# Four-layer attention and mixture-of-experts stack: SiLU gate split into sigmoid and product, logits of batch 0 before its projection, an earlier wait for the router's read

## The diff under test

There are four edits. In layers 0 to 2 ACT computes a sigmoid of the gate into `xn` and DVE multiplies it into `g_out`. In layer 3 ACT computes the sigmoid of each batch and POOL does the product. In layers 1 and 3 PE does the logits of batch 0 and the turn of batch 2 before the projection of batch 0. In layer 3 PE waits for `route_read` before attention's first step, where it used to wait before step 2.

```diff
             turn(0)
             turn(1)
+            logits(0)
+            turn(2)
             project_batch_tensor(pe, run, 0)
-            turn(2)
-            logits(0)
             turn(3)
...
         def gate_scalar(act, layer):
 
             act.wait_ge(mix_ready, layer + 1)
-            act.activation(g_out[:, :, :], g_out[:, :, :], ACT.Silu).then_inc(mix_sigmoid, 1)
+            act.activation(xn[:, :, :], g_out[:, :, :], ACT.Sigmoid).then_inc(mix_sigmoid, 1)
 
         def gate_silu_vector(dve, step, layer):
             dve.wait_ge(mix_sigmoid, layer + 1)
+            step(dve.tensor_tensor(g_out[:, :, :], g_out[:, :, :], xn[:, :, :], ALU.mult))
...
             for st in steps:
-                if run == 1 and st.t == 2:
-                    pe.wait_ge(route_read, 2)
                 for n in range(NF):
...
         def experts3_gate_scalar(act, b):
             act.wait_ge(f3_reduced, BT * b + BT)
-            act.activation(g_out[:, BT * b:BT * b + BT, :], g_out[:, BT * b:BT * b + BT, :], ACT.Silu).then_inc(f3_silu, 1)
+            act.activation(xn[:, BT * b:BT * b + BT, :], g_out[:, BT * b:BT * b + BT, :], ACT.Sigmoid).then_inc(mix_sigmoid, 1)
+
+        def experts3_gate_gpsimd(pool):
+            for b in range(BATCH):
+                tiles = slice(BT * b, BT * b + BT)
+
+                pool.wait_ge(mix_sigmoid, 3 + b + 1)
+                pool.tensor_tensor(g_out[:, tiles, :], g_out[:, tiles, :], xn[:, tiles, :], ALU.mult).then_inc(f3_silu, 1)
...
             attend_gpsimd(pool, 1, range(GROUPS + 3), iter(()), [0] * (GROUPS + 3))
+            experts3_gate_gpsimd(pool)
...
             pe.wait_ge(at_qk, 6)
+            pe.wait_ge(route_read, 2)
             attend_tensor(pe, 1, all_steps(pe, 1))
```

## What the kernel has to compute

```python
x = L0_attn_X                      # (4, 512, 128) f32
for layer in range(4):
    xn = layernorm(x)
    s = mixer[layer](xn)           # retention, causal attention, 3 minGRU passes, causal attention
    g = silu(experts[layer](xn))   # top 1 with a capacity; top 2 of 8; top 2 of 16 + shared; top 2 of 8
    x = x + s * g
```

## Baseline

| | |
|---|---|
| time, median of 3 runs | 965.53 us (964.48 to 968.42) |
| profiled execution | 965.53 us, span 963.8 us |
| PE busy | 748.3 us (78%) |
| DVE busy | 621.6 us (64%) |
| ACT busy | 443.0 us (46%) |
| POOL busy | 303.6 us (31%) |
| chain that ended last | PE 57%, DVE 22%, ACT 6%, issue 5%, DMA 4%, POOL 3% |
| layer 3: projection of batch 0 starts on PE | 735.20 us |
| layer 3: first score matmul on PE | 761.61 us |
| layer 3: first row maximum on DVE | 764.19 us |

### Profiler output for the unedited kernel

How to read it: one execution, slowest core, us unless ns; L and a number is a source line. 1 busy time by engine, 2 the same in 40 slices (tenths; PEclk the granted TensorE clock), 3 DMA queues, 4 the chain that set the end, 5 groups by cost and what they waited for, 6 DMA issues and landing times.

```text
span 963.8 us, 17643 instructions
## 1 busy us (share of the span) xinstructions
PE 748.3 (78%) x6120; PEld 498.8 (52%) x6121; DVE 621.6 (64%) x1087; ACT 443.0 (46%) x961; POOL 303.6 (31%) x450
## 2 busy tenths in 40 slices
PE   4769787716489999999976449986946689999984
PEld 3337554414245799755545325873744355555432
DVE  3622456697968544488654673436487978888588
ACT  3312223243137757467755151635435157777653
POOL 3422255541754000256301374157702111111000
PEclk9979989956659999899985689987676779999998
DMA  9954000001743123133150012521700932221001
GB/s 332 333 173 142 28 17 14 14 16 66 203 150 100 36 79 82 39 89 90 43 121 1 14 42 77 154 74 46 202 5 18 259 101 62 59 59 40 1 1 44
DMA packets 73464, 82.52 MB, mean 86 GB/s; under 512 B 11200, under 2 KB 57024, under 8 KB 73152
## 3 DMA queue, kind: packets, MB, share of 16 engines
q1 hardware_dynamic: 65888, 64.22, 23.2%
q0 software_dynamic: 7520, 17.58, 6.1%
HBM read 47.30 MB, written 34.08 MB: 84 GB/s over the span
## 4 chain that ended last, share of the span: by engine, by line
PE 57%; DVE 22%; ACT 6%; issue 5%; DMA 4%; POOL 3%; SPq 2%; ACTq 0%; DVEq 0%; POOLq 0%
PE banks L1411 8%; PE banks L1364 6%; PE banks L1336 4%; PE banks L1743 4%; PE banks L1750 3%; PE banks L903 2%; PE banks L385 2%; PE banks L1386 2%; PE banks L2255 2%; PE banks L1884 2%; PE banks L1877 2%; PE banks L2053 2%; POOL rows_in L816 2%; SPq L1192 2%; DVE arena L1943 2%
## 5 line engine op out<-in xcount | busy, mean ns | idle before, releaser
L1526 DVE TENSOR_REDUCE arena<-banks 128x1 f32<-128x384 f32 (+3 forms) x352 | 205.7, 636 | 49.0 <-PE banks L1344 46.0
L1622 ACT ACTIVATE arena<-banks 128x512 f32<-128x512 f32 x320 | 177.1, 598 | 90.1 <-PE banks L1386 80.5
L1336 PE MATMUL banks<-arena 56*128 56x384 bf16 (+3 forms) x512 | 136.1, 330 | 22.0 <-DMA arena<-k_rows 19.9
L1364 PE MATMUL banks<-arena 56*128 56x384 bf16 (+3 forms) x512 | 122.8, 311 | 12.6 <-ACT arena L1622 4.3
L816 POOL DMA_INDIRECT rows_in<-xn,slots x80 | 84.4, 1055 | 79.0 <-DVE slots L768 40.0
L1341 PE MATMUL banks<-masks 64*128 64x128 bf16 (+2 forms) x352 | 93.0, 264 | 0.0
L1411 PE MATMUL banks<-arena 128*18 128x512 f32 (+3 forms) x1024 | 89.6, 445 | 0.0
L827 POOL DMA_INDIRECT arena<-rows_out,slots x80 | 80.5, 1007 | 23.6 <-issue 21.8
L1386 PE MATMUL banks<-masks 64*128 64x256 bf16 (+1 forms) x320 | 81.5, 255 | 0.0
L1364 PEld LDWEIGHTS banks<-arena 56*128 56x128 bf16 x512 | 42.2, 95 | 73.2 <-ACT arena L1622 48.8
L1344 PE MATMUL banks<-masks 64*128 64x64 bf16 (+2 forms) x352 | 75.7, 215 | 0.0
(11 more groups left out here) (290 smaller groups left out, 1641.5 us busy)
## 6 DMA issues: line engine op xcount, KB each, us to landing
arena<-q_rows SPq DMA_DIRECT2D x32, 224.0 KB
arena<-k_rows SPq DMA_DIRECT2D x32, 224.0 KB
rows_out<-arena POOLq DMA_DIRECT2D x22, 256.0 KB, 2.8
arena<-in_L_ffn_W SPq DMA_DIRECT2D x16, 256.0 KB, 3.1
rows_in<-zeros SPq DMA_DIRECT2D x1, 3072.0 KB, 18.1
q_rows<-arena SPq DMA_DIRECT2D x8, 384.0 KB, 5.6
k_rows<-arena SPq DMA_DIRECT2D x8, 384.0 KB, 5.9
arena<-rows_in SPq DMA_DIRECT2D x12, 256.0 KB, 3.2
```

The source lines that it names most:

```text
L1336: pe.matmul(banks[:, bank, g * length:(g + 1) * length], stack_q[rows_at, h, qt * P:(qt + 1) * P], stack_k[rows_at, h, 0:length], start=(g ...
L1364: pe.matmul(banks[:, bank, col:col + SEQ - kt * P], stack_k[rows_at, h, kt * P:(kt + 1) * P], stack_q[rows_at, h, kt * P:SEQ], start=start ...
L1526: dve.tensor_reduce(neg_max[:, st.t % 2, first:first + heads, qt], banks[:, bank, 0:heads * length].rearrange("p (g l) -> p g l", g=heads) ...
L1622: act.activation(to, scores, ACT.Exp).then_inc(at_exp, 1)
```

## Forecast, written ahead of the run

The prediction took the unoverlapped hand-overs between layers, one batch of 512 tokens at a time, as the bound. It summed 2.3 + 1.0 + 2.2 + 1.8 + 1.1 = 8.4 us to 974 us, range 969.5 to 978.5.

## On the chip

Change in run time: +0.62%.

The changed kernel takes 970.98 us (median of 20 runs, 965.47 to 977.09); the kernel before, timed beside it, takes 964.87 us (20 runs, 960.74 to 968.42). The ratio is 1.0062 with a 95% interval of 1.0045 to 1.0080, so the change costs 6.0 us (4.3 to 7.7). The profiled execution has a span of 969.5 us, 5.7 more than before.

A forecast was written before the change was run, and what follows sets the result against it.

The forecast's parts named there:

- five terms: Gate products in layers 0 and 2 (2.3, 1.0), PE order in layers 1 and 3 (2.2, 1.8), router wait (1.1): 8.4 us.
- The order: Layers 1 and 3: projection 0 stands behind logits 0 and the turn of batch 2; +2.2 and +1.8 us.
- PE would be at its high clock more often: Layer 1: by projection 0's later start PE is more often at high clock, shortening the projection by 1 to 2 us.
- The products: DVE's 2.29 us gate product: +2.3 in layer 0, 0 in layer 1 (fits before the mix), 1.0 left in layer 2.
- every delay in a hand-over goes into the end: Between layers nothing overlaps the chain from batch 0's gate to the first scores, so a delay there reaches the end.
- Layer 3's product on POOL: Layer 3: POOL multiplies 128x512 with 4.7 us of room before the last mix multiply; 0 us.
- The earlier wait for the router's read: Layer 3: PE's scores wait for DVE's splits and logits copy; DVE's first maximum moves from 764.19 to about 765.2, +1.1 us.
- the first fill: Layer 3: after DVE's splits and logits copy, PE needs 1.6 us for it before DVE's first maximum.
- The strongest way to the other side: Early high clock and DMA round trips absorb both projection delays; gates leave about 3.3 us, wait nothing: 968.5 us; within 0.5%: 0.15.

## Review

### Why the prediction was right in direction and wrong in several terms

The forecast was 974 us, 8.4 us over before, from five terms. The change costs 6.0 us (4.3 to 7.7) and takes 970.98 us.

**The main cause is the new order on PE.** With that edit alone in the kernel before, the time rose by 6.7 us (ratio 1.0070, 1.0044 to 1.0095), as much as with all four edits. Each time PE now does the logits of batch 0 and the turn of batch 2 before the projection of batch 0, on which the whole next attention hangs, and DVE idles meanwhile (7.28 us in layer 3 against 4.03). In ten profiles, five with each order, the stretch from the mix to DVE's first read of the projection grew by 2.5 us in layer 1 and by 3.0 us in layer 3. The delay is in the changed kernel too, but its net price there is smaller: with the old order put back and all else kept, the changed kernel took 968.97 us, +4.1 over before, 1.9 us less than the changed kernel's +6.0 (an estimate, 3.1 either way).

**The order, forecast 2.2 + 1.8 us: right mechanism, too small.** The rows price it directly: 1.72 us for the logits, 1.12 for the turn, 0.19 of waiting. The prediction put the projection 3.0 us later and took 1 to 2 us off again, on the ground that PE would be at its high clock more often when the projection began. That step failed. (Its own arithmetic slips there too: 3.0 less 1 to 2 is 1 to 2, and it entered 2.2 for layer 1.) The four wide matmuls of the projection took 2.91 us in layer 1 (3.02 before) and 3.62 us in layer 3 (3.62 before). Over the ten profiles the layer 1 mean is 3.2 us with the new order and 3.5 with the old. The two terms measure 5.5 us and not 4.0.

**The products, forecast 2.3 in layer 0, 0 in layer 1, 1.0 in layer 2: right where they stand, not seen at the end.** In layer 0 the first mix multiply starts 2.1 us later (over nine profiles, 207.4 us on average with the products and 205.2 without). In layer 2 a 2.28 us product stands where DVE had idled 1.28, so 1.0 is left. But alone they cost 2.5 us (-0.2 to 5.3), and beside the new order they cost less than nothing: added to the new order alone they took the time from +6.7 to +4.2 us, and with SiLU put back in layers 0 to 2 of the changed kernel it rose from +6.0 to +8.1. Each of these two differences is within its noise (3.4 either way); they agree with each other.

**The step that failed for all terms: that every delay in a hand-over goes into the end.** The prediction added its delays up and let nothing give time back. In the profiled pair the stretches between mixes and projections can be added up exactly. Longer are the start up to layer 0's mix (2.0 us), the hand-over into layer 1 (3.1), the stretch from layer 1's mix to layer 2's (0.9), the hand-over into layer 3 (2.8) and the last mix (1.1), together 9.9. Shorter are layer 1's attention (1.2), its output projection (2.7; from the first to the last mix multiply 12.93 against 10.27) and layer 3's attention (0.3), together 4.2. The difference is the 5.7 us between the two spans. The output projection ran at 1.2 GHz throughout before and partly at 2.4 GHz after.

How far that holds beyond one pair of profiles is shown in part. The projection's short form showed in three of the five profiles with the products and in none of the five without; one profile for each kernel could be chance, but the clocks of all runs point the same way. The mean granted clock is 0.857 with the order alone (11 runs) and 0.856 in the changed kernel with SiLU back in layers 0 to 2 (9 runs); with order and products together it is 0.865 (12 runs), and in the changed kernel 0.863 (30 runs). Within one kernel, 0.01 of clock goes with 3.5 to 6.4 us, so the difference would be worth some 2.5 to 5 us, an estimate. It can account for products that cost nothing beside the new order. How much of the missing 3.7 us it is stays open, since the kernel before has nearly the changed kernel's mean clock (0.862 in 71 runs); why the two parts together go with a higher clock stays open too.

Chance in each execution comes on top: the same kernel before ranged over 11.8 us in 34 runs, from 957.53 us at a granted clock of 0.874 to 969.36 at 0.856. The Trainium skill, "TensorE: Matmul & The Clock Gate", part 1, says that the gate's window runs freely and does not start with the kernel, so that the place of the rise varies. That range fits with it and does not prove it. Added delay of DVE of 5.3 us in layer 0 cost 3.7 us (0.8 to 6.5), which decides nothing.

**Layer 3's product on POOL, forecast 0: wrong.** The prediction asked whether the product would be ready in time, and it is, with 4 us to spare. It did not ask what DVE does meanwhile. The last product overlaps a DVE multiply that reads two tensors from SBUF, which takes 1.75 us instead of 0.69. The last stretch grew from 5.43 to 6.49 us in five of five profiles with the POOL product, and in none of five without it. The term is 1.1 us in the traces; the times (+0.2 us with this edit alone, -2.3 to 2.8) are too coarse to confirm it.

**The earlier wait for the router's read, forecast +1.1 us: wrong.** DVE's first row maximum does come 0.8 to 1.0 us later against its read of the projection (24.4 to 24.6 us against 23.5 to 23.7), as forecast; the 1.6 us that the prediction took for the first fill, from no row, measured 1.5 from the end of the logits' copy to the first maximum. But two steps on, the first value matmul comes 43.6 to 44.3 us after that read in all ten profiles, whatever the wait. The prediction stopped at the first instruction that moved and took its delay as one of the end. With only the wait put back, the changed kernel took 973.23 us, +7.3 us (4.6 to 10.0), no faster.

**The sum, and luck.** The stages measured over all profiles are 2.5 + 3.0 (order), 2.1 + 1.0 (products) and 1.1 (POOL), 9.7 us, and the kernel is 6.0 us slower. That the forecast of 8.4 came near is in part luck: too low a price for the order and none for POOL's product were partly offset by a wait that costs nothing, and the 3.7 us that came back were not foreseen. The strongest way to the other side, that the projection delays are absorbed and only the gates' 3.3 us stay, did not come true: the order alone cost 6.7 us. (Its 968.5 us should read 968.8.)

### What to carry to other kernels

At a hand-over, list what hangs on each item of an in-order queue and put first the item with the longest chain behind it: 3 us of useful but unhurried work ahead of the first projection, in two hand-overs, cost 6.7 us alone, as much as the whole change. Do not add up the prices of parts measured one at a time: the products cost 2.5 us alone, and beside the new order the time fell by 2.5 us with them. Before moving an elementwise product to POOL, look at what DVE reads in those microseconds, not only at when the product must be ready. And follow a delay to a stage where it still shows, a few steps on, before it enters the sum.

### What the hardware showed beyond what was expected

- A 128x512 f32 multiply of two SBUF tensors on DVE took 1.75 us where a like multiply on POOL was already running, 0.69 us alone; POOL's, which had begun during a DVE add of two SBUF tensors, took 1.70 us, and 1.27 alone. POOL's products beside DVE reductions or beside DVE multiplies with one operand in PSUM stretched neither.
- A sigmoid of 128x2048 on ACT takes what SiLU takes, 1.91 us. Before, ACT loaded a table (1.28 us, at 194.65 us) between layer 0's last sigmoid and its SiLU; with the sigmoid in its place this load is gone, as is a like one at 702.69 us, but in layer 0 ACT idled 6.5 us there in any case. POOL needs 1.27 us for a product that DVE does in 0.69; the Trainium skill, "GPSIMD Engine Reference", section 3.1, puts POOL at about half of DVE's speed for a tensor_tensor, and the rows agree (1.8 times as long).
- Where PE's clock rose within the first steps of attention and in the output projection differed between profiles of nearly the same kernel: layer 1's attention had two lengths 1.9 us apart (276.6 and 278.5 us on average) and its output projection two lengths 2.7 us apart. One profile against one can't tell whether such an amount is chance or comes from the code; the granted clock averaged over many runs (0.863 against 0.856 with and without the products, beside the new order) can.
